# Two layers of attention in fp32: the order of the start, the split of the first row product, and the bank of a late transpose

**Profile.** How to read it: one execution, slowest core, us unless ns; L and a number is a source line. 1 busy time by engine, 2 the same in 40 slices (tenths; PEclk the granted TensorE clock), 3 DMA queues, 4 the chain that set the end, 5 groups by cost and what they waited for, 6 DMA issues and landing times.

```text
span 282.8 us, 4532 instructions
## 1 busy us (share of the span) xinstructions
PE 278.5 (98%) x1585; PEld 237.9 (84%) x1585; DVE 229.4 (81%) x425; ACT 178.1 (63%) x331; POOL 82.8 (29%) x127
## 2 busy tenths in 40 slices
PE   8999999999999999999999999999999999999995
PEld 7888888888888888887888888888888888888894
DVE  1899878798788998988887898869688687869962
ACT  2698666756766765675666847466576657566641
POOL 1888406705365056701102015410100101010000
PEclk9999999999999999999999999999999999999999
DMA  6211231110010100101010010120201121012312
GB/s 169 54 39 26 52 36 41 37 39 0 1 37 3 37 4 9 29 2 37 0 39 0 0 38 3 36 41 12 64 2 37 37 37 41 0 37 40 53 33 65
DMA packets 12613, 8.97 MB, mean 32 GB/s; under 512 B 2672, under 2 KB 11632, under 8 KB 12592
## 3 DMA queue, kind: packets, MB, share of 16 engines
q0 software_dynamic: 1680, 3.96, 6.8%
q1 hardware_dynamic: 10480, 4.66, 6.5%
q10 hardware_dynamic: 432, 0.07, 0.1%
HBM read 6.56 MB, written 2.13 MB: 31 GB/s over the span
## 4 chain that ended last, share of the span: by engine, by line
PE 98%; ACT 0%; issue 0%; DVE 0%
PE scores L967 32%; PE y L1010 30%; PE pT L985 20%; PE aux L930 4%; PE aux L914 3%; PE aux L909 2%; PE aux L846 1%; PE scores L935 1%; PE scores L1010 1%; PE aux L840 1%; PE pT L840 1%; PE aux L896 0%; PE aux L902 0%; PE aux L891 0%; PE aux L875 0%; ACT o_tok L566 0%
## 5 line engine op out<-in xcount | busy, mean ns | idle before, releaser
L792 DVE TENSOR_SCALAR_CACHE_REDUCE nscores<-scores,c_all 128x1024 f32<-128x1024 f32 x64 | 82.0, 1281 | 23.6 <-PE scores L967 22.6
L620 ACT ACTIVATE pT_hi<-pT 128x512 fp32r<-128x512 f32 x128 | 69.3, 595 | 26.2 <-PE pT L985 25.3
L806 DVE TENSOR_TENSOR pT_lo<-pT,pT_hi 128x512 fp32r<-128x512 f32 x128 | 82.0, 682 | 2.9 <-ACT pT_hi L620 2.7
L626 ACT ACTIVATE probs<-nscores,neg_max 128x1024 f32<-128x1024 f32 x64 | 74.0, 1156 | 1.6 <-DVE nscores L792 1.4
L985 PE MATMUL pT<-ident,probs 128*128 128x128 f32 x512 | 66.8, 273 | 0.0
L985 PEld LDWEIGHTS pT<-ident,probs 128*128 128x128 f32 x512 | 59.0, 142 | 5.2 <-issue 0.6
L1010 PE MATMUL y<-pT_hi,v_hi 128*128 128x512 f32 (+1 forms) x128 | 54.6, 427 | 0.0
L967 PE MATMUL scores<-r_hi,q_hi 128*128 128x512 f32 x128 | 51.8, 405 | 0.0
L967 PE MATMUL scores<-r_lo,q_hi 128*128 128x512 f32 x128 | 50.7, 396 | 0.0
L967 PE MATMUL scores<-r_hi,q_lo 128*128 128x512 f32 x128 | 50.3, 394 | 0.0
L1010 PE MATMUL y<-pT_lo,v_hi 128*128 128x512 f32 (+1 forms) x128 | 49.5, 387 | 0.0
(11 more groups left out here) (166 smaller groups left out, 295.6 us busy)
## 6 DMA issues: line engine op xcount, KB each, us to landing
inv_all<-inv_rows POOLq DMA_DIRECT2D x15, 256.0 KB, 4.5
x_in<-in_x_dram SPq DMA_DIRECT2D x8, 256.0 KB, 3.8
out_dram<-o_tok SPq DMA_DIRECT2D x7, 256.0 KB, 2.4
out_dram<-o_tok SPq DMA_DIRECT2D x2, 128.0 KB, 1.8
inv_rows<-inv_sum POOLq DMA_DIRECT2D x15, 2.0 KB, 8.8
w_in<-in_L_conv_w_qkv_dram SPq DMA_DIRECT2D x1, 192.0 KB, 3.3
w_in<-in_L_conv_wq_dram ACTq DMA_DIRECT2D x1, 64.0 KB, 3.0
w_in<-in_L_conv_wk_dram SPq DMA_DIRECT2D x1, 64.0 KB, 3.1
```

What stands on the lines that cost most here:

```text
L620: nc.scalar.activation(pT_hi[g % 2][:, PER * half:PER * (half + 1), P * q:P * (q + 1)], pT[half][:], ACT.Copy).then_inc(pT_hi_ready[half], 1)
L626: nc.scalar.activation(probs[n % PBUFS][:], nscores[n % 2][:], ACT.Exp, scale=-1.0, bias=neg_max[:, n:n + 1], accum_out=row_sum[:, n:n + 1 ...
L792: nc.vector.tensor_scalar(nscores[n % 2][:], scores[n % 2][:], c_all[:, n:n + 1], None, ALU.subtract, ALU.min, accum_out=neg_max[:, n:n + ...
L806: nc.vector.tensor_tensor(pT_lo[g % 2][:, rows, cols], pT[half][:], pT_hi[g % 2][:, rows, cols].bitcast(F32), ALU.subtract).then_inc(pT_lo ...
```

**Timings so far.**

| what | value |
| --- | --- |
| median of 3 runs | 284.18 us |
| the profiled execution | 284.58 us, its span 282.8 us |
| TensorE matmul (PE) busy | 278.5 us, 98% of the span |
| VectorE (DVE) busy | 229.4 us, 81% |
| ScalarE (ACT) busy | 178.1 us, 63% |
| GpSimd (POOL) busy | 82.8 us, 29% |
| granted TensorE clock | 1.00 in every stretch asked |
| chain of waits that ended last | PE 98% |
| `wk`, 64 KB, issue to landing | 3.1 us, issued at 1.28 |
| `x_in`, 256 KB, issue to landing | 3.8 us, first half issued at 0.80 |

**Task.**

```python
# layer 0, per image: x is (1024 tokens, 128)
q, k, v = x @ wq + bq, x @ wk + bk, x @ wv + bv
attn = softmax(q @ k.T * 128 ** -0.5)
x = (attn @ v) @ wp + bp + x
# layer 1, per image
h = group_norm(x, gamma, beta)          # 32 groups of 4 channels
q, v, k = split(h @ w_qkv + b_qkv, 3)
x = (softmax(scale * q @ k.T) @ v) @ w_out + b_out + x
```

**Change tried.**

- `wk` is issued before the first half of image 0 on its queue, and `bq` is loaded straight behind the transposed `wq`, as column 129 of that tile. The bias of `q` that was a product of its own (`u`, three products) becomes one product in the first use of `q`, and one column of the product for `u`.
- `M` is made ahead of `x`. The first 128 tokens are transposed alone, then the other three tiles of the first half; the second half and `u` come behind the first `q`.
- The seven products with a zero tile, at the start, become five at the start, one ahead of `M` and two ahead of the first `x` tile.
- The row product and its sum are made for the first tile alone, then for the three others; the sum of those three stands behind the first `nscores`.
- The six products of the first scores are in another order.
- The transpose of the last group but one goes to a bank of `scores1`, not to `aux`.

```diff
@@ -47,7 +47,7 @@
     CHUNKS = N // COLS
-    WARM_UP = 7
+    WARM_UP = {("wT", 0, 0): 5, ("M", 0, 0): 1, ("xT", 0, 0): 2}
     PER = COLS // P
@@ -103,8 +103,8 @@
         aux_at[n, place] = use
-    for i, use in enumerate([("wT", 0, 0), ("xT", 0, 0), ("M", 0, 0), ("xT", 0, 1), ("u", 0, 0), ("q", 0, 0),
-                              ("q", 0, 2)]):
+    for i, use in enumerate([("wT", 0, 0), ("M", 0, 0), ("xT", 0, 0), ("xT", 0, 2), ("q", 0, 0), ("xT", 0, 1),
+                              ("u", 0, 0), ("q", 0, 2)]):
         put(-1, i, *use)
@@ -164,11 +164,11 @@
     bank_of = dict.fromkeys(aux_number, "aux")
-    bank_of |= {("xT", 0, 0): "pT0", ("xT", 0, 1): "pT1", ("M", 0, 0): "y", ("u", 0, 0): "scores1", ("q", 0, 1): "pT0",
+    bank_of |= {("o", len(groups) - 2, 0): "scores1", ("xT", 0, 0): "scores0", ("xT", 0, 2): "pT0", ("xT", 0, 1): "pT1", ("M", 0, 0): "y", ("u", 0, 0): "scores1", ("q", 0, 1): "pT0",
                 ("q", 0, 2): "y"}
     in_bank = {name: [aux_at[k] for k in aux_order if bank_of[aux_at[k]] == name] for name in bank_of.values()}
-    def q_cols(s, c):
+    def part_cols(s, c):
         if s == 0 and c != 1:
...
@@ -341,12 +343,15 @@
                 return [(x_lo_ready, (s - 1) * CHUNKS + c + 1)]
-            return [(aux_hi, hi_number["xT", 0, c] + 1), freed(("xT", 0, c))]
+            part = c if c else 2
+            return [(aux_hi, hi_number["xT", 0, part] + 1), freed(("xT", 0, part))]
         def row_terms(n):
             s, i = n // TILES, n % TILES
-            return s * CHUNKS + i // PER + 1 if s < B else B * CHUNKS + (s - B) * V_PARTS + i // 3 + 1
+            if n == 0:
+                return 1
+            return 1 + (s * CHUNKS + i // PER + 1 if s < B else B * CHUNKS + (s - B) * V_PARTS + i // 3 + 1)
         def span(g):
@@ -376,13 +381,12 @@
                     if b >= 2:
-                        sp.wait_ge(*freed(("xT", b - 2, c)))
+                        sp.wait_ge(*freed(("xT", b - 2, 2 if b == 2 and c == 0 else c)))
                         sp.wait_ge(v_lo_ready, (b - 2) * CHUNKS + c + 1)
-                        sp.wait_ge(dots_ready, (b - 2) * CHUNKS + c + 1)
+                        sp.wait_ge(dots_ready, (b - 2) * CHUNKS + c + 2)
                     sp.dma_start(x_in[b % 2][:, rows, :], x_tok[b, :, rows, :]).then_inc(x_ready[b][c], 16)
-                    if b == 0 and c == 0:
-                        sp.dma_start(w_in[0][:, 1, :], wk).then_inc(k_in, 16)
-
+
+            sp.dma_start(w_in[0][:, 1, :], wk).then_inc(k_in, 16)
             load_image(0)
@@ -421,22 +425,24 @@
             POOL_STEPS = 4 * NEWTON_STEPS + 2
-            def row_products(s, c):
+            def row_products(s, c, a=0, b=PER):
                 if s:
-                    pool.wait_ge(c_ready, (s - 1) * CHUNKS + c + 1)
+                    pool.wait_ge(c_ready, (s - 1) * CHUNKS + c + 2)
                 pool.wait_ge(x_ready[s][c], 16)
-                nc.gpsimd.tensor_tensor(dots[c][:, :, :P], x_in[s % 2][:, PER * c:PER * (c + 1), :],
-                                        u0[:, None, :P].broadcast_to([P, PER, P]), ALU.mult).then_inc(dots_ready, 1)
+                nc.gpsimd.tensor_tensor(dots[c][:, a:b, :P], x_in[s % 2][:, PER * c + a:PER * c + b, :],
+                                        u0[:, None, :P].broadcast_to([P, b - a, P]), ALU.mult).then_inc(dots_ready, 1)
             pool.wait_ge(ident_ready, 1)
-            pool.wait_ge(qk_bias_in, 16 * 2)
+            pool.wait_ge(qk_bias_in, 16)
             nc.gpsimd.tensor_scalar(bk_rows[:], ident[:], 0.0, b_in[0][:, WK[0]:WK[0] + 1], ALU.mult, ALU.add
                                     ).then_inc(bk_rows_ready, 1)
             pool.wait_ge(*freed(("u", 0, 0)))
             for c in range(CHUNKS):
                 nc.gpsimd.tensor_copy(dots[c][:, :, P], u0[:, P:P + 1].broadcast_to([P, PER])).then_inc(const_ready, 1)
-                row_products(0, c)
+                if c == 0:
+                    row_products(0, 0, 0, 1)
+                row_products(0, c, c == 0)
             nc.gpsimd.memset(ones[:], 1.0).then_inc(ones_ready, 1)
...
@@ -537,8 +543,8 @@
             act.dma_start(w_in[0][:, 0, :], wq).then_inc(q_in, 16)
-            for i, b in enumerate((bq, bk)):
-                act.dma_start(b_in[0][:, i:i + 1], column(b)).then_inc(qk_bias_in, 16)
+            act.dma_start(wqkT[0][:, 0, P:P + 1], column(bq)).then_inc(q_bias_in, 16)
+            act.dma_start(b_in[0][:, 1:2], column(bk)).then_inc(qk_bias_in, 16)
             nc.scalar.preload_act_table(ACT.Exp)
@@ -549,12 +555,17 @@
                     return
+                if use == ("q", 0, 0):
+                    act.wait_ge(aux_ready, u + 1)
+                    nc.scalar.activation(fb0[:], row[:, P:P + 1], ACT.Copy, scale=-factor).then_inc(fb_ready, 1)
                 if kind == "q":
-                    cols = q_cols(s, c)
+                    cols = part_cols(s, c)
                     row = row[:, :cols.stop - cols.start]
                 act.wait_ge(aux_ready, u + 1)
                 if kind == "xT":
                     if s == 0:
+                        cols = part_cols(s, c)
+                        row = row[:, :cols.stop - cols.start]
                         nc.scalar.activation(r_hi[b][:, cols], row, ACT.Copy).then_inc(aux_hi, 1)
@@ -574,9 +585,8 @@
                 elif kind == "wT":
-                    nc.scalar.activation(wqkT[s][:], tiles[:, 0:2, :], ACT.Copy).then_inc(freed(use)[0], 1)
+                    nc.scalar.activation(wqkT[s][:, :, :P], tiles[:, 0:2, :], ACT.Copy).then_inc(freed(use)[0], 1)
                 elif kind == "u":
-                    nc.scalar.activation(fb0[:], row[:, P + 1:P + 2], ACT.Copy, scale=-factor).then_inc(fb_ready, 1)
                     nc.scalar.activation(u0[:], row[:, :P + 1], ACT.Copy, scale=factor).then_inc(freed(use)[0], 1)
@@ -645,17 +655,19 @@
                 if kind == "xT" and s == 0:
+                    cols = part_cols(s, c)
+                    row = row[:, :cols.stop - cols.start]
                     nc.vector.tensor_tensor(r_lo[b][:, cols], row, r_hi[b][:, cols].bitcast(F32), ALU.subtract
                                             ).then_inc(freed(use)[0], 1)
                 elif kind == "q":
                     bias = fb[:, j:j + 1] if l else fb0[:]
-                    cols = q_cols(s, c)
+                    cols = part_cols(s, c)
                     row = row[:, :cols.stop - cols.start]
                     nc.vector.scalar_tensor_tensor(q_lo[:, cols], row, bias, q_hi[:, cols].bitcast(F32),
                                                    ALU.add, ALU.subtract).then_inc(freed(use)[0], 1)
                 elif use == ("wT", 0, 0):
                     dve.wait_ge(aux_ready, u + 1)
-                    nc.vector.tensor_copy(wqkT[0][:], tiles[:, 0:2, :]).then_inc(freed(use)[0], 1)
+                    nc.vector.tensor_copy(wqkT[0][:, :, :P], tiles[:, 0:2, :]).then_inc(freed(use)[0], 1)
                 elif kind == "M":
@@ -721,12 +733,12 @@
                     nc.vector.tensor_copy(shift[:], row[:, 2 * PAIR:3 * PAIR]).then_inc(freed(use)[0], 1)
-            def sum_products(s, c):
-
-                k = s * CHUNKS + c
+            def sum_products(s, c, a=0, b=PER):
+
+                first = (s * CHUNKS + c) * PER
                 dve.wait_ge(const_ready, c + 1)
-                dve.wait_ge(dots_ready, k + 1)
-                nc.vector.tensor_reduce(c_all[:, k * PER:(k + 1) * PER], dots[c][:], AX.X, ALU.add
+                dve.wait_ge(dots_ready, s * CHUNKS + c + 1 + (b == PER))
+                nc.vector.tensor_reduce(c_all[:, first + a:first + b], dots[c][:, a:b, :], AX.X, ALU.add
                                         ).then_inc(c_ready, 1)
@@ -768,9 +780,9 @@
             first_uses = dict(uses(-1, 0))
-            for use in (("wT", 0, 0), ("M", 0, 0), ("xT", 0, 0), ("xT", 0, 1), ("q", 0, 0), ("q", 0, 2)):
+            for use in (("wT", 0, 0), ("M", 0, 0), ("xT", 0, 0), ("xT", 0, 2), ("q", 0, 0), ("xT", 0, 1), ("q", 0, 2)):
                 read_aux(use, first_uses[use])
-            sum_products(0, 0)
+            sum_products(0, 0, 0, 1)
             for n in range(END):
@@ -817,6 +829,8 @@
                     nc.vector.tensor_scalar(pr[:], pr[:], inv_sum[:, n:n + 1], None, ALU.mult).then_inc(probs_ready, 1)
+                if n == 0:
+                    sum_products(0, 0, 1)
                 if n == 1:
@@ -835,10 +849,13 @@
                 if kind == "xT":
-                    pe.wait_ge(x_ready[b][c], 16)
-                    for i in range(PER):
-                        last = nc.tensor.transpose(tiles[:, i, :], x_in[j][:, PER * c + i, :], ident[:])
+                    pe.wait_ge(x_ready[b][c % 2], 16)
+                    part = part_cols(s, c)
+                    for i, t in enumerate(range(part.start // P, part.stop // P)):
+                        last = nc.tensor.transpose(tiles[:, i, :], x_in[j][:, t, :], ident[:])
                 elif kind == "o":
```

(41 more changed lines are left out.)

**Effect.** New time over old: 1.0030, so close to no change.

The changed kernel takes 285.00 us (median of 8 runs, 284.61 to 285.38) against 284.13 us before (8 runs, 283.82 to 284.41): a ratio of 1.0030, 95% interval 1.0019 to 1.0041. The change costs about 0.9 us. The profiled execution took 284.65 us, its span is 282.9 us.

A forecast was written before the change was run, and what follows sets the result against it. TensorE, busy for 98% of the span, left only the first 17 us and last microsecond; VectorE was as full up to slot 3. +0.3 to +0.4 us at the start and -0.1 at the end gave 284.4 us, range 283.4 to 285.2.

The forecast's parts named there:

- The weights: At the start: `wk` issued about 0.48 us earlier starts the weight transposes and `M` that much sooner.
- The zero products: Ahead of the first `x` tile: two at 0.48 us each cost almost 1 us, first `r_hi` read near 7.1 us.
- The rest of `q`: After the first `q_hi`: second `r_hi` and `u` on ScalarE come between, so `q_lo` starts 0.2 to 0.8 us later.
- TensorE's own start: First 17 us: TensorE may gain up to 0.6 us, but meets VectorE's full chain at slot 3 and loses it.
- the first scores: At the start, after the first `q`: they should start within about 0.3 us of where they did.
- the split sum: VectorE's row sum: about 0.2 us ahead of the first `nscores`, 0.5 behind it, nothing saved in all.
- the other bank: At the end: last transposes wait for `r` (279.52), no longer for the copy (279.69); 0.15 us gained at most.
- +0.35 us at the start: The forecast's start term, given as +0.3 to +0.4 us, beside -0.1 at the end.

**Why the prediction was right in its direction and wrong in its reasons.**

The prediction was 284.4 us, slower by 0.3, with a range of 283.4 to 285.2; 285.0 was measured. The range held it, but the loss that came is not the loss that was summed up. That the direction came out right was luck: without the instruction fetch told of next, the changed kernel is level with the one before. The likeliest outcome was put at within 0.2% (0.44); the measured +0.30% has the next chance, slower by over 0.2% (0.31).

**The main cause of the 0.9 us is an instruction fetch in the last store.** The change gives ScalarE one instruction more. Its instructions are fetched in blocks of 8 KB, by packets on the DMA engines that carry the data too. With 448 instructions and not 447 the last block is fetched at 280.89 us and not at 283.74, past the end of the span. So it falls into the last store and holds up one DMA engine's share of it: the store lands in 2.7 us and not in 1.8. One redundant wait of ScalarE taken out of the changed kernel brings it to 284.13 us, and one harmless wait added to the kernel before brings that to 285.01 us. The Trainium skill says, in "Runtime: NRT & Kernel Launch", section "Instruction fetch mechanics", that the sequencer drives its own DMA queue to fetch the next block while it executes the current one, and that the cost is mostly hidden. The trace agrees on the fetch and not on the cost here: it is hidden from the engine, but not from a store that shares the DMA engine, 0.9 us. The Trainium skill's block of 16 KB is what the 13 packets of q8 have (0.21 MB); those of q14, where ScalarE's come, have 8 KB (9 packets, 0.07 MB), and there the measurement decides. That the store has to wait for a single late share agrees with the Trainium skill's "DMA: Bandwidth & Descriptors", section "Why a DMA increments its semaphore by 16 and not by 1": the engines finish independently, and the semaphore counts them all. The forecast had no term for anything behind the last copy.

**The weights: `wk` is issued 0.48 us earlier, so the weight transposes start that much sooner.** Undersized. They started at 3.40 us and not at 4.51, 1.11 us sooner. `wk` landed in 2.1 us, where it had taken 3.1 behind the first 256 KB of `x`, and the zero products ahead of the transposes ended at 3.61 us and not at 4.46, as they are five and not seven. Both had to come earlier; which of the two set the new start was not taken apart.

**The zero products: two ahead of the first `x` tile cost almost 1 us, so the first `r_hi` is read near 7.1 us.** Wrong. It started at 5.63 us. The four records of the two products took 0.61 us, not 4 x 0.24: by the durations TensorE ran at its full rate of 2.4 GHz there (records 0.11 us apart from 4.77 us on), and the price was read from the first microseconds, when it ran at 1.2 GHz (0.21 us apart until 4.04).

**The rest of `q`: `q_lo` starts no earlier, rather 0.2 to 0.8 us later, since the second `r_hi` and `u` now stand in ScalarE's way.** Wrong. It started at 8.47 us where it had been 9.42, 0.95 us earlier. The two did run in between, at 7.19 and 7.67 us, but the last product that the rest of `q_hi` reads ended only at 7.48 + 0.34 = 7.82, and `q_hi` started at 7.86: they cost next to nothing.

**TensorE's own start may gain up to 0.6 us, but meets VectorE at slot 3 and loses it.** Right in its mechanism, though the first scores came further ahead than the 0.3 us that the forecast named for them. TensorE reaches its full rate at another time in each run, so the fair comparison is with a profile of the old start in which it came early too (the kernel before with one wait of ScalarE more). Against that one the first score product came 0.53 us sooner (7.66 and 8.19), the first `nscores` 0.89 us (9.41 and 10.30), the second 0.16 us (12.02 and 12.18), and so did the second probability transposes (15.94 and 16.10), where TensorE now waited 0.41 us for `pT_lo`. Between the two `nscores` stands the second part of the split sum; in all the sum takes 0.28 + 0.55 us and not 0.68, 0.15 more, where the forecast had 0.2 + 0.5 and no difference. With the sums of image 0 cut short, the stretch from the first score product to the transposes fell from 8.28 to 7.89 us, as short as in the kernel before (7.90).

**0.15 us gained at most by the other bank.** Right, and nearly nothing: from the start of the last product with the values to the end of the last copy it is 1.78 us (278.06 to 279.84), before 1.83 us (278.72 to 280.55). The transposes wait for `r` in place of the copy.

So the sum was made of +0.35 us at the start, which isn't there: with the fetch out of the way the ratio to the kernel before is 1.0001, and its interval of 0.9990 to 1.0011 (0.3 us to either side) leaves no gain or loss that can be told from nothing. And the sum lacked the +0.87 us at the end, which is all of the outcome.

**What to carry to other kernels.**

When the engines finish earlier and the span doesn't, look behind the last copy: which DMA lands last, in how many microseconds, and whether an instruction packet is on the queues beside it. Here one instruction more on a side engine moved its last fetch by 2.85 us, so before a small loss at the end is put down to a change, add or take away a harmless instruction of that engine. Early work on one engine is worth what the fullest engine behind it lets through: here a lead of 0.53 us in the first score products was 0.16 us at the second probability transposes, and in the median it could not be told from nothing.

**What the runs showed that was not expected.**

- An instruction fetch costs a store 0.8 to 0.9 us when it falls into it, in both kernels (2.7 and 2.6 us to landing in place of 1.8). In both kernels, and in each with one wait of ScalarE added or taken away, the last fetch started 1.0 us after the end of ScalarE's instruction 447.
- TensorE's full rate, 2.4 GHz, comes at another time in each run, and the page's granted clock of 1.00 doesn't show it: the rate at the start has to be read from durations. Before, in two runs of the same start, the second four transposes of `x` took 0.95 us (0.21 us apart, at 1.2 GHz) and 0.60 us (0.11 us apart):

```profile
6.28 0.95 PE L840 MATMUL pT<-ident,x_in 128*128 128x128 f32 x4
```

```profile
5.94 0.60 PE L841 MATMUL pT<-ident,x_in 128*128 128x128 f32 x4
```

  In both TensorE had worked since 1.11 us almost without a gap. The second run is that of the kernel before with one wait of ScalarE more. Its later steps:

```profile
8.19 0.50 PE L968 MATMUL scores<-r_hi,q_hi 128*128 128x512 f32 x1
...
10.30 1.28 DVE L793 TENSOR_SCALAR_CACHE_REDUCE nscores<-scores,c_all 128x1024 f32<-128x1024 f32 x1
...
12.18 1.28 DVE L793 TENSOR_SCALAR_CACHE_REDUCE nscores<-scores,c_all 128x1024 f32<-128x1024 f32 x1
...
16.10 1.16 PE L986 MATMUL pT<-ident,probs 128*128 128x128 f32 x8
...
278.24 0.28 PE L1011 MATMUL scores<-pT_lo,v_hi 128*128 128x256 f32 x1
```

  The last product with the values started at 278.72 us in the first run and at 278.24 in the second. Against that second run the changed kernel's 278.06 is a lead of 0.18 us, where the two profiles of the comparison show 0.66: the other 0.48 us lies between two runs of the same start and is not the change's. The Trainium skill says in "TensorE: Matmul & The Clock Gate", section "What's actually happening", that the point at which the clock is released varies from run to run, with where the first product falls. These rows agree that it varies; as the first product starts at 1.11 us in both, they don't show why. The times of the changed kernel with one wait less fall into two groups (six runs at 283.80 to 284.01 us, six at 284.25 to 284.91); whether the clock makes them wasn't tried.
- `wk` of 64 KB landed in 1.9 to 2.1 us as the first on its queue (four profiles) and in 3.0 to 3.3 us behind 256 KB (three profiles).
